# A one-core decoder layer: new instruction lists for its second half, explicit lists for passage and drain, and key columns added up by GpSimd

## The diff under test

The column sums of the keys are made in two steps: GpSimd adds the four chunks of 128 features in pairs (`key_chunks`, at steps T + 6 and T + 8), and TensorE sums the result with one product a batch in the place of four. In the second half each engine's `b_step` has another order, and TensorE's makes the scores of tile i in step i, not in step i + 1. The step loop ends at tile NT - 3, and a list of its own for each engine (`drain`) holds what follows; the passage's lists are reordered. VectorE finishes the last three tiles, before two, and they are stored out of `q_x`. The diff is cut: ScalarE's `b_step`, the passages of three engines and the middle of the drains are left out.

```diff
@@ -96,6 +96,8 @@
         rdg = kvt[:, 1]
         cT_s = sb("cT_s", [P, B, DC, CP], F32)
         wp_s = sb("wp_s", [P, DC, PH], F32)
+        gw_half = cT_s.rearrange("p b c n -> p (b c n)")[:, 0:2 * GW].rearrange("p (c n) -> p c n", c=2)
+        gw_sum = wp_s.rearrange("p c n -> p (c n)")[:, 0:B * GW].rearrange("p (b n) -> p b n", b=B)
         bn1 = sb("bn1", [P, 6], F32)
         bn2 = sb("bn2", [P, 6], F32)
...
@@ -203,13 +205,14 @@
         def f32(ap):
             return ap.bitcast(F32)
 
-        def run(a_step, seam, b_step, first, last):
+        def run(a_step, seam, b_step, first, drain):
 
             for i in range(FIRST, NT):
                 a_step(i)
             seam()
-            for i in range(first, NT + last):
+            for i in range(first, LAST):
                 b_step(i)
+            drain()
 
         def has(i, lag):
 
@@ -220,7 +223,8 @@
             return t // T if isinstance(t, int) else bb
 
         A_LAG = 2
-        LATE = NT - 2
+        LATE = NT - 3
+        LAST = NT - 2
         FIRST = 4
 
         def loaded(eng, sems, t, slot):
@@ -294,7 +298,7 @@
                     sp.dma_start(out_t[t], yo[:, t % 2, :]).then_inc(stored[t % 2], 16)
                 else:
                     sp.wait_ge(s["outd_set"], t - LATE + 1)
-                    sp.dma_start(out_t[t], xin[:, t % 2, :]).then_inc(stored[t % 2], 16)
+                    sp.dma_start(out_t[t], q_x[:, t, :]).then_inc(stored[t % 2], 16)
 
             def b_step(i):
                 if has(i, 7):
@@ -302,7 +306,11 @@
                 if has(i, -2):
                     load_b(i + 2)
 
-            run(a_step, lambda: None, b_step, -2, 7)
+            def drain():
+                for t in range(LAST - 7, NT):
+                    store(t)
+
+            run(a_step, lambda: None, b_step, -2, drain)
             for n in range(2):
                 sp.wait_ge(stored[n], 16 * (NT // 2))
 
...
@@ -378,6 +386,18 @@
             k_rope(2)
             q_rope(1)
 
+            def key_chunks(n):
+
+                if n == 0:
+                    pool.wait_ge(s["g_out"], B)
+                    pool.wait_ge(s["wp_out"], B)
+                if some(n):
+                    pool.wait_ge(s["gp_set"], n)
+                pool.tensor_tensor(gw_half, gw[:, n, 0:2, :], gw[:, n, 2:4, :], ALU.add).then_inc(s["gp_half"], 1)
+                pool.wait_ge(s["gp_half"], n + 1)
+                pool.tensor_tensor(gw_sum[:, n, :], gw_half[:, 0, :], gw_half[:, 1, :], ALU.add)\
+                    .then_inc(s["gp_set"], 1)
+
             def a_step(i):
                 if has(i, 0):
                     xT_lo(i)
@@ -390,6 +410,8 @@
                     x_lo(i - 1)
                 if has(i, 2):
                     q_rope(i - 2)
+                if i in (T + 6, T + 8):
+                    key_chunks((i - (T + 6)) // 2)
 
             def pad_products():
 
...
@@ -431,23 +453,23 @@
                 pool.tensor_tensor(yo[:, t % 2, :], q_x[:, t, :], y9, ALU.add).then_inc(s["out_set"], 1)
 
             def b_step(i):
-                if has(i, -3):
-                    head_products(i + 3)
+                if has(i, 7):
+                    output(i - 7)
                 if has(i, 3):
-                    norm_scale(3, i - 3, 0, "y8_set", i - 3 - 3)
-                if has(i, 0):
-                    norm_scale(2, i, 0, "e_set", i - 3)
-                if has(i, 6) and i - 6 < LATE:
+                    norm_scale(3, i - 3, 0, "y8_set", i - 6)
+                if has(i, 6):
                     column_scales(i - 6)
                 if has(i, -3):
                     normalise_q(i + 3)
-                if has(i, 6) and i - 6 < LATE:
-                    output(i - 6)
+                if has(i, 0):
+                    norm_scale(2, i, 0, "e_set", i - 3)
+                if has(i, -5):
+                    head_products(i + 5)
 
             def seam():
...
+            def drain():
+                output(NT - 9)
+                norm_scale(3, NT - 5, 0, "y8_set", NT - 8)
+                norm_scale(2, NT - 2, 0, "e_set", NT - 5)
+                column_scales(NT - 8)
...
+
+            def drain():
+                integers_out(NT - 8)
+                distances(NT - 4)
+                score_scale(NT - 3)
+                gauss(NT - 4)
...
@@ -1114,13 +1216,18 @@
                 dve.wait_ge(s["sc_set"], t + 1)
                 dve.reciprocal(sm_[:, t % 4, 11:12], sm_[:, t % 4, 10:11]).then_inc(s["inv_set"], 1)
 
-            def last_output(t):
+            def late_scaled(t):
 
                 dve.wait_ge(s["P8_done"], t + 1)
+                if t >= LATE + 2:
+                    dve.wait_ge(s["outd_set"], t - LATE - 1)
                 dve.scalar_tensor_tensor(xin[:, t % 2, :], psF[:, :], sm_[:, t % 4, 10:11], rsb[:, :],
                                          ALU.mult, ALU.mult).then_inc(s["yd_set"], 1)
+
+            def late_output(t):
+
                 dve.wait_ge(s["yd_set"], t - LATE + 1)
-                dve.tensor_tensor(xin[:, t % 2, :], q_x[:, t, :], xin[:, t % 2, :], ALU.add)\
+                dve.tensor_tensor(q_x[:, t, :], q_x[:, t, :], xin[:, t % 2, :], ALU.add)\
                     .then_inc(s["outd_set"], 1)
 
             def b_step(i):
@@ -1128,26 +1235,28 @@
                     above_window(i - 2)
                 if has(i, -2):
                     inverse_denominators(i + 2)
-                if has(i, 2):
-                    below_window(i - 2)
                 if has(i, 5):
                     quant_scale(i - 5)
                 if has(i, 2):
-                    best_score(i - 2)
+                    below_window(i - 2)
+                if has(i, -1):
+                    qT_lo(i + 1)
                 if has(i, 5):
                     inverse_scale(i - 5)
+                if has(i, 2):
+                    best_score(i - 2)
+                if has(i, -3):
+                    denominators(i + 3)
+                if has(i, 2):
+                    exponent_bias(i - 2)
                 if has(i, 4):
                     norm_bias(3, i - 4, 0)
-                if has(i, 2):
-                    exponent_bias(i - 2)
                 if has(i, 0):
                     first_sum(i)
                 if has(i, 3):
                     second_sum(i - 3)
                 if has(i, 2):
                     inverse_sum(i - 2)
-                if has(i, 0):
-                    statistics(2, i, "x1_set")
                 if has(i, 2):
                     attention(i - 2)
                 if has(i, 3):
@@ -1157,58 +1266,140 @@
                 if has(i, 3):
                     mean_variance(3, i - 3, "normed3")
                 if has(i, 0):
-                    mean_variance(2, i, "e_set")
+                    statistics(2, i, "x1_set")
                 if has(i, 4):
                     row_maximum(i - 4)
-                if has(i, -3):
-                    denominators(i + 3)
                 if has(i, 2):
                     attT_lo(i - 2)
-                if has(i, -2):
...
+
+            def drain():
+                above_window(NT - 4)
+                quant_scale(NT - 7)
+                qT_lo(NT - 1)
+                below_window(NT - 4)
+                norm_bias(3, NT - 6, 0)
+                best_score(NT - 4)
...
+                inverse_scale(NT - 3)
+                second_sum(NT - 1)
+                statistics(3, NT - 1, "x2_set")
+                row_maximum(NT - 2)
+                mean_variance(3, NT - 1, "normed3")
+                quant_scale(NT - 2)
+                inverse_scale(NT - 2)
+                norm_bias(3, NT - 1, 0)
+                late_scaled(NT - 3)
+                row_maximum(NT - 1)
+                quant_scale(NT - 1)
+                inverse_scale(NT - 1)
+                late_scaled(NT - 2)
+                late_output(NT - 3)
+                late_output(NT - 2)
+                late_scaled(NT - 1)
+                late_output(NT - 1)
+
+            run(a_step, seam, b_step, 2, drain)
 
 
...
@@ -1329,12 +1520,10 @@
             def key_sums():
 
                 pe.wait_ge(s["kvt_set"], 1)
-                pe.wait_ge(s["wp_out"], B)
+                pe.wait_ge(s["gp_set"], B)
                 for n in range(B):
-                    for c in range(DC):
-                        last = pe.matmul(psX[:, n * GW:(n + 1) * GW], ones[:, :], gw[:, n, c, :],
-                                         start=c == 0, stop=c == DC - 1)
-                    last.then_inc(s["gc_mm"], 1)
+                    pe.matmul(psX[:, n * GW:(n + 1) * GW], ones[:, :], gw_sum[:, n, :], start=True, stop=True)\
...
@@ -1489,55 +1678,88 @@
                     pe.matmul(psQT[:, :], id_b[:, :], rq[:, 0, :], start=True, stop=True)
 
             def b_step(i):
-                if has(i, 1):
-                    score_product(i - 1)
-                if has(i, -2):
-                    qn_transposes(i + 2)
                 if has(i, 0):
                     x1_transposes(i)
-                if i >= NT + 3:
```

(324 more changed lines are left out.)

12 lines of the change are left out of this document (5 added, 7 removed).

## The program it belongs to

```python
# x: (2, 2048, 512) f32; ctx: (2, 77, 512) f32
x = x + attn(layernorm(x), Wq, Wk, Wv, Wo)
x = x + xattn(ctx, layernorm(x), W_a, W_p, V_p)
x = x + ffn(layernorm(x), rhs)

def attn(x, Wq, Wk, Wv, Wo):        # linear attention, 16 heads of 32
    q, k, v = split_heads(x @ Wq), split_heads(x @ Wk), split_heads(x @ Wv)
    q, k = relu(rope(q)), relu(rope(k))
    vk = einsum('bhke,bhkd->bhed', pad_with_1(v), k)
    num = einsum('bhed,bhld->bhle', vk, q)
    return merge(num[..., :-1] / (num[..., -1:] + 1e-6)) @ Wo

def xattn(q, c, W_a, W_p, V_p):     # here q is ctx and c is x
    p = Sq * sigmoid(tanh(c @ W_p.T) @ V_p.T)
    window = clip(int(p) - 2 + arange(4), 0, Sq - 1)
    scores = einsum('btwq,cq,btc->btw', q[window], W_a, c)
    a = softmax(scores) * exp(-(window - p) ** 2 / 2)
    return einsum('btw,btwq->btq', a, q[window])

def ffn(x, rhs):                    # int8 with absmax scales
    return int8(x / sx) @ int8(rhs / sr) * sx * sr
```

## Baseline

| what | value |
|---|---|
| median of three runs | 537.98 us (537.11 to 538.75) |
| profiled execution, its own time | 535.96 us |
| profiled execution, span | 533.8 us |
| PE busy | 525.4 us (98%) |
| DVE, POOL, ACT busy | 458.1 us (86%), 412.2 us (77%), 289.4 us (54%) |
| granted TensorE clock | 1.000 |
| `key_sums` products (L1335) | x16 records, 317 ns mean, 2.6 us |
| `keep_warm` products (L1489) | x24, 379 ns mean, 6.8 us |

### Its profile

How to read it: one execution, slowest core, us unless ns; L and a number is a source line. 1 busy time by engine, 2 the same in 40 slices (tenths; PEclk the granted TensorE clock), 3 DMA queues, 4 the chain that set the end, 5 groups by cost and what they waited for, 6 DMA issues and landing times. The chain is left out here.

```text
span 533.8 us, 9513 instructions
## 1 busy us (share of the span) xinstructions
PE 525.4 (98%) x2634; PEld 426.1 (80%) x2649; DVE 458.1 (86%) x1096; ACT 289.4 (54%) x681; POOL 412.2 (77%) x517
## 2 busy tenths in 40 slices
PE   8999999999999999999999999999999999999986
PEld 7788888888878888888887788888888888888852
DVE  6898989888788769889886789999999999999895
ACT  7334343343463523343323546777777777777784
POOL 2788887877476867887865645799999999999675
PEclk9999999999999999999999999999999999999999
DMA  7246121227121211121100011122222222222112
GB/s 275 85 131 211 55 80 40 78 69 252 40 79 41 79 41 56 64 79 41 59 21 20 5 57 56 45 75 70 75 80 80 80 79 82 80 80 80 61 60 99
DMA packets 24207, 41.89 MB, mean 78 GB/s; under 512 B 4025, under 2 KB 4409, under 8 KB 24155
## 3 DMA queue, kind: packets, MB, share of 16 engines
q1 hardware_dynamic: 24155, 41.30, 23.8%
HBM read 32.90 MB, written 8.39 MB: 77 GB/s over the span
## 5 line engine op out<-in xcount | busy, mean ns | idle before, releaser
L1224 PE MATMUL bank<-wqh,R 128*128 128x512 f32 x384 | 131.6, 404 | 0.0
L1224 PE MATMUL bank<-wkh,R 128*128 128x512 f32 x384 | 130.3, 401 | 0.3 <-DVE wkl L795 0.3
L1224 PE MATMUL bank<-R 128*128 128x512 f32 (+1 forms) x480 | 121.3, 393 | 1.5 <-DVE R L795 1.5
L1224 PEld LDWEIGHTS bank<-R 128*128 128x128 f32 (+1 forms) x480 | 89.9, 188 | 23.3 <-DVE R L795 2.7
L1224 PEld LDWEIGHTS bank<-wqh,R 128*128 128x128 f32 x384 | 72.4, 188 | 17.0 <-DVE F L833 0.4
L1224 PEld LDWEIGHTS bank<-wkh,R 128*128 128x128 f32 x384 | 72.2, 188 | 17.1 <-issue 0.8
L341 POOL TENSOR_TENSOR R<-yo,R 128x512 fp32r<-128x512 f32 x32 | 41.6, 1298 | 55.5 <-ACT R L472 55.5
L472 ACT ACTIVATE R<-yo 128x512 fp32r<-128x512 f32 x32 | 20.2, 632 | 115.5 <-PE bank L1224 114.6
L1224 PE MATMUL bank<-wkl,R 128*128 128x512 f32 x192 | 75.9, 396 | 0.0
L1224 PE MATMUL bank<-wql,R 128*128 128x512 f32 x192 | 75.9, 395 | 0.0
L331 POOL TENSOR_TENSOR F<-F 128x256 f32<-128x256 f32 x64 | 57.7, 902 | 11.7 <-DVE F L833 8.3
(11 more groups left out here) (130 smaller groups left out, 1064.1 us busy)
## 6 DMA issues: line engine op xcount, KB each, us to landing
xin<-in_x SPq DMA_DIRECT2D x64, 256.0 KB, 2.7
yo<-in_x_T SPq DMA_DIRECT2D x32, 256.0 KB, 2.8
out<-yo SPq DMA_DIRECT2D x30, 256.0 KB, 2.0
q_x<-in_wk SPq DMA_DIRECT2D x4, 256.0 KB, 3.3
q_x<-in_wq SPq DMA_DIRECT2D x4, 256.0 KB, 5.2
q_x<-in_rhs_T SPq DMA_DIRECT2D x1, 1024.0 KB, 5.7
q_x<-in_wa_T SPq DMA_DIRECT2D x1, 1024.0 KB, 8.1
wv_s<-in_wv SPq DMA_DIRECT2D x1, 1024.0 KB, 5.8
```

The lines of the kernel that those rows point to most:

```text
L1224: last = pe.matmul(ps, a(c), m(c), start=opens and c == 0 and k == 0, stop=closes and c == n - 1 and k == 2)
```

## On the chip

Faster: a run takes 0.63% less time than it did.

The changed kernel takes 533.26 us (median of six runs, 533.05 to 534.45); the kernel before took 537.05 us in its six (536.12 to 538.75). The ratio is 0.9937 with a 95% interval of 0.9925 to 0.9949, which is 2.7 to 4.0 us. The two medians lie 3.8 us apart; by the ratio, which is used from here on, the change makes the kernel faster by about 3.4 us.

What follows compares the result with a forecast made beforehand. TensorE was taken to bound the kernel almost everywhere, so gains come from work removed from its stream or from the drain. 538.0 - 1.9 - 2.5 = 533.6 us, range 530.0 to 538.0 us.

Steps and rivals of the forecast that it cites:

- 1.9 us of products taken off TensorE: First half, column sums of the keys: six of eight f32 products removed at 0.31 us each, off the end.
- 2.5 us in the drain: After the last tile's context product: explicit lists put at 2.5 us in all, an estimate with a wide margin.
- GpSimd's additions cost nothing: First half: four added additions, under 4 us, in a stretch where GpSimd idles 53 of 250 us; should cost nothing.
- the passage between the halves would bring nothing: Between the halves: packed on TensorE, so a gain of about zero.
- a new order has nothing to win in the loop: Second half: TensorE is busy 59.79 us of 60, so reordered lists gain nothing there.
- the wait of 0.42 us: Drain: the last tile's context product waited 0.42 us for VectorE behind unrelated work, called avoidable.
- The second piece: Drain: 0.8 us from the last quantise's end to its transposes, three keep-warm products between; called avoidable.
- The way to the other side: Second half: VectorE's order makes TensorE wait 0.25 us in about 27 tiles, 6.7 us; slower by over 0.3%: chance 0.13.

## Afterwards

### Why the prediction was right in the total and off in two terms

The prediction was 533.6 us, from 1.9 us of products taken off TensorE and 2.5 us in the drain. 533.26 us were measured, and the direction and the main cause were right. That the total came so close is in part luck. The gain forecast was 4.4 us and the measured one is 3.4 us (3.8 us between the medians); the sum began at 538.0 us, the median of three runs, and these were the three slowest of the six in which the kernel before took 537.05 us. The two errors offset each other.

The main cause of the 3.4 us is work taken out of a full TensorE. Eight f32 products over 182 columns became two, and the stretch from their start to the next product fell from 2.35 to 0.50 us. With this edit alone the kernel ran 2.0 us faster (interval 1.3 to 2.7), and the new lists without it gave 1.4 us (interval 1.0 to 1.9). The forecast of 1.9 us came from the pace of the score products, 1.24 us for four of the same width; the trace gave 1.85 us.

That GpSimd's additions cost nothing also held. The forecast had them at under 4 us and named no row for it; they take 3.0 us (two of 0.97 and two of 0.51), more than 45 us ahead of the product. In the kernel before with this edit alone the way from the first query product to the column sums was 255.03 us (255.01 without it), and the way from the sums to the last attention product was 1.88 us shorter, all that the sums had lost. The Trainium skill, "GPSIMD Engine Reference", section 4.1, "Engine selection", would put an elementwise addition on VectorE, since GpSimd takes about twice as long with two inputs. The trace agrees on the ratio: GpSimd's 128x512 addition took 1.27 us and VectorE's 0.69 us. GpSimd's additions still pay here, because they are off the path.

That the passage between the halves would bring nothing was right: from the product behind the column sums to the fourth context product it is 336.46 - 268.09 = 68.37 us before and 335.43 - 267.01 = 68.42 us after. That a new order has nothing to win in the loop, where TensorE is full, was wrong by about 0.4 us: the 24 steps from there to the 28th context product take 500.62 - 336.46 = 164.16 us before and 499.14 - 335.43 = 163.71 after. Neighbouring attention products start 6.82 to 6.83 us apart after and 6.83 to 6.85 before. In the rows these 0.02 us a tile lie between the transposition of the attention and the next context product, 432.22 - 429.28 = 2.94 us before and 430.94 - 428.03 = 2.91 after; why was not tried.

The term that was mis-sized is the drain: 2.5 us forecast, 0.9 us measured. From the start of the last attention product to the end it took 29.67 us, and 28.76 after; with the step loop put back in the place of the explicit drain lists it took 29.65 us again, and the whole kernel 534.26 us, 2.3 us faster than before. The forecast named two pieces. The first was the wait of 0.42 us of the last context product for VectorE behind unrelated work. The kernel before, timeline of all engines:

```profile
518.28 0.29 PE L1447 MATMUL bank<-id_s,wsum 128*81 128x128 f32 x1
...
518.92 0.69 DVE L1101 TENSOR_REDUCE sm_<-wv_s 128x1 f32<-128x512 f32 x1 [0.20 <-ACT wv_s L707]
...
519.52 0.28 DVE L795 TENSOR_TENSOR R<-bank,R 81x128 fp32r<-81x128 f32 x1
```

And the changed kernel:

```profile
516.72 0.34 PE L1636 MATMUL bank<-id_s,wsum 128*81 128x128 f32 x1 [0.15 <-DVE wsum L1185]
...
517.43 0.29 DVE L897 TENSOR_TENSOR R<-bank,R 81x128 fp32r<-81x128 f32 x1
...
517.78 0.98 PE L1415 MATMUL bank<-R 81*128 81x512 f32 x3
```

VectorE's piece for the context product (the low half of the transposed attention) follows the transposition after 0.71 us, before after 1.24, since another tile's row maximum no longer keeps VectorE from it. The product still starts right behind that piece; that TensorE shows no gap is due to keep-warm products in front of it. This piece was won in full: the product starts 15.14 us after the last attention product, not 15.72. The second piece was the wait of the last tile's transposes for keep-warm products. The quantise of that tile is followed by its transposes after 0.78 us (start to start), not 1.50; taking three keep-warm products away there in the kernel before brought its last addition 0.63 us nearer. But the new lists gave half of this piece back. The timeline of all engines at the end of the changed kernel:

```profile
522.24 0.81 ACT L751 ACTIVATE wv_s<-q_x,st 128x512 f32<-128x512 f32 x1
...
522.76 0.75 DVE L1224 SCALAR_TENSOR_TENSOR xin<-bank,sm_,rsb 128x512 f32<-128x512 f32 x1 [0.67 <-PE bank L1671]
...
523.42 0.68 DVE L1203 TENSOR_REDUCE sm_<-wv_s 128x1 f32<-128x512 f32 x1
...
524.52 0.72 ACT L759 ACTIVATE wo_s<-wv_s,sm_ 128x512 f32<-128x512 f32 x1 [0.95 <-DVE sm_ L1217]
...
525.30 0.40 PE L1657 MATMUL bank<-id_b,wo_s 128*128 128x128 bf16 x4 [0.19 <-ACT wo_s L759]
```

The last tile's normalised row is there at 522.24 + 0.81 = 523.05 us, but VectorE, which now also finishes the third last tile, is in that tile's output until 523.42, so the row maximum and the quantise come 0.37 us later. Counted from the last context product, the quantise starts at 6.74 us, before at 6.38; the 0.72 us won behind it become 0.35 at the last addition. With the 0.58 us of the first piece this makes the 0.93 us by which the way to the last addition shrank. What holds that output up is told by the profile's chain that ended last, in the changed kernel:

```profile
517.33 0.56 POOL st L335
518.23 0.73 ACT wo_s L759
518.99 0.46 ACT wo_s L766
520.02 0.82 PE bank L1671 x3
520.86 0.70 ACT wv_s L773
521.70 1.04 PE bank L1671 x4
523.42 0.69 DVE sm_ L1203
524.52 0.73 ACT wo_s L759
```

This part of it begins at GpSimd's power for the second last tile, for which VectorE waits ahead of the third last tile's inverse scale, and goes over that tile's quantise and two int8 products to the row maximum (523.42) and the quantise (524.52) of the last tile. With that inverse scale moved ahead of the wait, the third last tile's output, the row maximum and the last addition came 0.22 us earlier. That the row maximum would gain the whole 0.37 us in front of this output is read from the rows; no run exchanged them. The remaining 1.3 us of the 2.5 had no row behind them: a guess that lists written out by hand would find more, and the runs found none of it.

The way to the other side, a VectorE order that stops TensorE in each tile, did not come: TensorE is busy for 59.79 us of 60 in the loop as before.

### What to carry to other kernels

Where one engine is busy without a gap, price a change by the work it takes out of that engine's stream, from the distance of starts of an equal piece, and expect all of it at the end; an engine with holes can do that work more slowly (here 3.0 us for 1.85) if it is far enough ahead. In a drain, price only the waits that a row shows, and look at what the same list puts in front of the next link, since two chains lay 0.37 us apart there and a gain on one was cut off by the other. When comparing two traces, count from a mark behind the beginning: here the beginning differed by up to 2.3 us between kernels that do the same there.

### What was not expected of the hardware

The first 13 us scatter by more than half of the whole gain: the first query product started at 10.73 to 13.04 us and the column sums at 265.74 to 268.02 us, in seven profiled executions with the same TensorE work up to there. The arrival of the first weights is little of it, since the first key product started at 5.98 to 6.30 us in all seven. In the two latest, the kernel before with the new column sums alone and the changed one with the drain by the step loop, TensorE went through most of the first key products at about half the pace of the kernel before (0.43 us from one start to the next, 6.86 to 7.29, against 0.23, 6.29 to 6.52), and in the changed kernel with two VectorE pieces exchanged through the first few, although the granted clock in these rows reads 1.00; in the changed kernel, with the column sums of before and without, it waited 0.55 and 0.41 us for VectorE between them. Why the pace differed is open. Behind the column sums the same lists repeat within about 0.1 us.
